# Fewer gathers ahead, a convolution with moving Toeplitz matrices, and expert weights read in place

## Chip, cores and metric

The kernel runs on eight cores of one Trainium2 chip. Every core holds all 32 batches of the activations and runs the same program, each on its own order of the batches. The metric is the device time in microseconds of the slowest core.

## The reference, cut to what matters

A decoder of four layers in f32 on 32 batches of 128 tokens with 128 channels. Each layer is an attention or mixer, a cross attention and a feed-forward part. Four parts bear on the change:

```python
# layer 0, text-vision block: a causal convolution over time, one kernel per channel
K = 2.0 * jnp.einsum('dn,dnl->dl', dC, powers).real
y = irfft(rfft(x, n=2 * L, axis=1) * rfft(K, n=2 * L).T[None], n=2 * L, axis=1)[:, :L] + x * D_skip
# layer 0, feed-forward: each token goes through the one of 8 experts that its gate chose
idx = jnp.argmax(gates, axis=1)
h = gelu(einsum('td,edf->etf', x, w1) + b1); y = einsum('etf,efd->etd', h, w2) + b2
out = take_along_axis(y, idx[None, :, None], axis=0)[0] * scores
# layer 1, mixer: the WKV recurrence over 128 steps, on k, v, r mixed from x and x shifted by a step
rwkv = sigmoid(r) * wkv(time_decay, time_first, k, v); return rwkv @ Wo.T
# layer 2, attention: its attention runs over the batch axis
```
Layer 1's feed-forward part chooses one of eight experts too, with relu. The layer normalization follows each part.

## The kernel before, in words

Twelve stages run one after another, each a block of instruction streams for PE, ACT, DVE, POOL and SP: 0 attention of layer 0, 1 text and vision (with the convolution, `s4d_convolve`, L3314), 2 `sorted_experts` as L0ffn (L1823), 3 `wkv_mix` (L2317), 4 cross attention L1x, 5 `sorted_experts` as L1ffn, 6 `batch_axis_attention` L2self (L1347), 7 cross attention L2x, 8 soft experts, 9 to 11 the attentions and experts of layer 3. In each stage SP first issues the loads of the stage that follows (`load_following`, L152).

**The convolution** works per channel: for each of 128 channels d, the stationary operand of one matmul is the channel's 128x128 Toeplitz matrix and the moving one is the activation of that channel, 32 columns for the 32 batches. 16 channels share a bank of PSUM, four banks take turns, and DVE copies each bank back into `Y` (L3343).

**The routed experts** sort the tokens by expert into 39 blocks of 128 tokens, each block with one expert. From positions of the tokens DVE and PE make, for every slot of a block, the row in `L0ffn_rows` (DRAM) that holds its token: `found`, then `source` (L2256 to L2258); `offset` is the place of each block's expert in the weights `W` (L2243). POOL gathers block k with an indirect DMA (L1954): 128 rows of 129 numbers. The gather of block k + LEAD waits for the statistics of block k, and LEAD gathers go first, all at once:

```python
for k in range(LEAD):
    gather(k)
for g in range(NGROUPS):
    for k in norm_group(g):
        if k + LEAD < BLOCKS:
            pool.wait_ge(R.stats_ready, k + 1)
            gather(k + LEAD)
    deviations(g)
```
PE runs one round per block k: transpose of block k+2 (`tp`, L2038), the products of block k+1 with the first matrix into `ph` (`up`, L2047), and those of block k with the second into `py` (`down`, L2054 the bias, L2057 the four products). ACT copies the transposed block and applies the function (L2098, L2112). DVE adds up the block, `z` (L2262), waits until PE has freed one of three buffers `ws`, reads the offset of block k+3 into a register and copies that expert's weights, both matrices, 1024 columns (L2132); then come the statistics (L2267), which release POOL's next gather, and the moments. When the stage is over its rows lie sorted in DRAM, and the next stage fetches them back into `X` by `place` (`fetch_rows`, L138, the gather is L144).

**The WKV stage** handles groups of four batches. POOL first fetches all 32 batches and then computes the shift of each group (L2378 to L2382); PE transposes group g+1 (L2392) after the products of group g with k, v and r (L2403, L2404), and later applies Wo (L2412); DVE does the scans and exponents (from L2498).

**The batch attention** fetches 12 batches, waits for the queries, and then in each group computes score products on POOL (L1415) and fetches the group three ahead.

## Time and profile before

| what | before |
|---|---|
| median of 3 runs | 2303.53 us (2299.93 to 2328.94) |
| the profiled execution | 2301.59 us |
| its span (slowest core, core 5) | 2299.9 us |
| spans of the eight cores | 2240.0 to 2299.9 us |
| mean granted clock of PE, core 5 | 0.718 |
| PE busy | 1541.1 us, 67% |
| DVE busy | 1370.7 us, 60% |
| POOL busy | 808.3 us, 35% |
| ACT busy | 729.1 us, 32% |

The profile is one execution, seen on core 5. Its span runs from the first to the last instruction; the execution's own time is 1.7 us longer. An averaged share tells little here, since the stages have different bounds; the stretches below are read one at a time. The clock is the share of full speed that PE was granted, 1.00 being the upper level (2.4 GHz) and 0.50 the lower (1.2 GHz).

### The profile page before, as it was taken

Reading aid. Unit: us, or ns where it says so; the run is one execution under the profiler, and the core shown is the slowest. Engines: PE = TensorE matmul, PEld = TensorE weight load, DVE = VectorE, ACT = ScalarE, POOL = GpSimd, SP = SyncE. Lnnn points to the kernel's source line nnn. Section 1 sums busy time; section 2 is a strip of 40 time slices with the busy share of each in tenths; the row PEclk is TensorE's granted clock in tenths of the full one; section 3 lists DMA queues with packets and bytes.
Section 4 is the critical chain, followed back from the end, with each engine's and each line's share of the span. In section 5 each row is a group of like instructions: output and inputs, shape, how many; then the busy total and the mean of one; then the engine's idle time right before and its main releaser. Section 6 shows DMA issues by size and latency. Waiting matters only on the chain. (4 is left out here: it accounts for less than half of the span.)

```text
span 2299.9 us, 34920 instructions; the slowest of 8 cores (2240.0 to 2299.9 us)
## 1 busy us (share of the span) xinstructions
PE 1541.1 (67%) x11980; PEld 1214.5 (53%) x11980; DVE 1370.7 (60%) x4717; ACT 729.1 (32%) x1895; POOL 808.3 (35%) x1117
## 2 busy tenths in 40 slices
PE   5989947777695763935538788774593125767668
PEld 4777734554484553922226666654592114646446
DVE  2577779999914644738963444446384964343342
ACT  2445533333303311623223333233370004322342
POOL 1699836666614423550121111111447510020200
PEclk9999956555657655977656777765795557878779
DMA  3000022200030044320002000009531001002000
GB/s 77 2 2 2 5 53 55 54 6 6 3 104 1 0 34 29 49 68 4 0 8 91 5 5 5 6 2 74 75 66 53 5 8 55 30 20 91 1 1 6
DMA packets 90240, 66.65 MB, mean 29 GB/s; under 512 B 28088, under 2 KB 84016, under 8 KB 89808
## 3 DMA queue, kind: packets, MB, share of 16 engines
q1 hardware_dynamic: 82016, 51.63, 12.4%
q0 software_dynamic: 5168, 11.91, 2.8%
q8 instruction: 98, 1.61, 0.3%
q10 hardware_dynamic: 2880, 0.86, 0.2%
q14 instruction: 78, 0.64, 0.1%
HBM read 52.55 MB, written 11.83 MB: 28 GB/s over the span
## 5 line engine op out<-in xcount | busy, mean ns | idle before, releaser
L439 POOL TENSOR_TENSOR L1x_ss<-L1x_ss,neghalf 128x2 f32<-128x2 f32 x32 | 22.6, 706 | 244.1 <-DVE L1x_ss L803 244.1
L3128 DVE MATCH_REPLACE8 topk_W<-topk_m,topk_W 128x120 f32<-128x120 f32 x384 | 98.4, 268 | 0.0
L1266 DVE TENSOR_REDUCE L0self_mpad<-L0self_bank 128x8 f32<-128x1024 f32 x64 | 75.4, 1219 | 30.4 <-PE L0self_bank L1095 30.4
L486 PE MATMUL L1x_bank<-L1x_q,L1x_k 32*120 32x128 f32 x1024 | 84.0, 313 | 0.0
L3125 DVE MAX8 topk_m<-topk_W 128x8 f32<-128x120 f32 x384 | 79.8, 271 | 0.0
L852 DVE COPY L1x_k<-L1x_bank 128x480 f32<-128x480 f32 x32 | 21.0, 657 | 98.0 <-PE L1x_bank L577 98.0
L1203 ACT ACTIVATE L0self_PT<-L0self_bank 128x1024 f32<-128x1024 f32 x64 | 65.5, 1024 | 42.7 <-PE L0self_bank L1110 42.7
L486 PEld LDWEIGHTS L1x_bank<-L1x_q,L1x_k 32*120 32x120 f32 x1024 | 70.5, 207 | 11.9 <-issue 7.6
L1110 PE MATMUL L0self_bank<-L0self_mT,L0self_sel 32*128 32x128 f32 x1024 | 75.9, 287 | 0.8 <-DVE L0self_mT L1281 0.4
L1110 PEld LDWEIGHTS L0self_bank<-L0self_mT,L0self_sel 32*128 32x128 f32 x1024 | 63.5, 190 | 14.2 <-DVE L0self_mT L1281 6.5
L3057 PE MATMUL topk_bank<-topk_wf,topk_cT 128*128 128x512 f32 x64 | 62.6, 1079 | 11.7 <-ACT topk_cT L3093 11.7
L682 ACT ACTIVATE L1x_oT<-L1x_bank 128x128 f32<-128x128 f32 x32 | 8.9, 278 | 184.5 <-PE L1x_bank L514 184.5
L666 ACT ACTIVATE L1x_PT<-L1x_bank 120x1024 f32<-120x1024 f32 x64 | 62.2, 1024 | 8.2 <-PE L1x_bank L486 8.2
L3050 PE MATMUL topk_bank<-topk_diag,topk_P 128*120 128x128 f32 x256 | 60.4, 410 | 5.4 <-POOL topk_diag L2988 5.4
L1954 POOL DMA_INDIRECT L0ffn_xb<-L0ffn_rows,L0ffn_source x39 | 38.2, 979 | 72.4 <-DVE L0ffn_source L2258 46.1
L1954 POOL DMA_INDIRECT L1ffn_xb<-L1ffn_rows,L1ffn_source x39 | 37.9, 971 | 73.1 <-DMA L1ffn_rows<-L1ffn_prob 42.8
L2412 PE MATMUL wkv_out_ps<-wkv_Wo,wkv_y 128*128 128x128 f32 x64 | 16.4, 438 | 69.9 <-DVE wkv_r L2542 65.2
L3081 ACT ACTIVATE topk_ex<-topk_S,topk_nmx 128x120 f32<-128x120 f32 x128 | 40.0, 382 | 61.2 <-DVE topk_nmx L3130 61.2
L3050 PEld LDWEIGHTS topk_bank<-topk_diag,topk_P 128*120 128x120 f32 x256 | 51.2, 291 | 11.8 <-POOL topk_diag L2988 6.7
L3336 PE MATMUL conv_ps<-Y,toeplitz 128*128 128x32 f32 x256 | 54.8, 401 | 1.5 <-PEq L64 1.5
L2993 POOL TENSOR_TENSOR topk_film<-topk_film,topk_bf 128x256 f32<-128x256 f32 x32 | 23.2, 725 | 92.3 <-ACT topk_film L3087 92.3
L3336 PEld LDWEIGHTS conv_ps<-Y,toeplitz 128*128 128x128 f32 x256 | 54.7, 333 | 1.7 <-issue 1.7
(839 smaller groups left out, 4953.5 us busy)
## 6 DMA issues: line engine op xcount, KB each, us to landing
toeplitz<-s4d_kernel SPq DMA_DIRECT2D x8, 1024.0 KB, 8.0
L2experts_table<-in_L_experts SPq DMA_DIRECT2D x8, 514.5 KB, 9.5
L3experts_table<-in_L_experts SPq DMA_DIRECT2D x8, 514.5 KB, 8.7
L0ffn_W<-in_L_experts_w SPq DMA_DIRECT2D x1, 4096.0 KB
L1ffn_W<-in_L_experts_w SPq DMA_DIRECT2D x1, 4096.0 KB
L0ffn_finished<-L0ffn_z SPq DMA_DIRECT2D x9, 256.0 KB
L1ffn_finished<-L1ffn_z SPq DMA_DIRECT2D x9, 256.0 KB
L0ffn_rows<-X SPq DMA_DIRECT2D x1, 2048.0 KB, 30.1
```

Of the source, the lines that this page charges most:

```text
L486: last = pe.matmul(scores[0:K, j, c * T:(c + 1) * T], k4[rows, c, :], q4[rows, c, :], start=True, stop=True)
L666: act.activation(PTs[p][:, own], scores[0:K, own].rearrange("k j (c t) -> k j c t", t=T), ACT.Exp, scale=scale).then_inc(pT_ready[half], 1)
L1110: last = pe.matmul(scores[:, j, c * T:(c + 1) * T], sel[rows(j), c, :], mT[half][rows(j), :], start=False, stop=True, skip_group_check=True)
L1203: act.activation(PTs[n % 2][:, own], scores[:, own, :].rearrange("k j (c t) -> k j c t", t=T), ACT.Exp, scale=-scale).then_inc(P_ready[hal ...
L1266: dve.tensor_reduce(mpad[half][:, own, 0:4], scores[:, own, :].rearrange("t j (c k) -> t j c k", k=T), AX.X, ALU.max).then_inc(max_ready[h ...
L1954: pool.indirect_dma_start(xb[:, k, :], None, rows, bass.IndirectOffsetOnAxis(ap=source[:, k:k + 1], axis=0)).then_inc(x_in[k % XS], 16)
L3050: last = pe.matmul(aT_ps, P[:, h, :], diag[:, h, :], start=h == 0, stop=h == H - 1)
L3057: pe.matmul(film_ps, cT[:], wf[:], start=True, stop=True).then_inc(R.film_psum, 1)
L3081: act.activation(ex[:, h, :], S[:, h, :], ACT.Exp, bias=nmx[:, h:h + 1], scale=scale).then_inc(R.exp_ready, 1)
L3125: dve.max(m8[:, q, h, :], src[:, h, :]).then_inc(R.sorted_, 1)
L3128: dve.match_replace(W[:, h, :], m8[:, q, h, :], src[:, h, :], TAKEN).then_inc(R.taken, 1)
L3336: last = pe.matmul(ps[c % LANES4][:, k % CH, :], toeplitz[:, k, :], Yd[:, k, :], start=True, stop=True)
```

## The change

Five things change.

1. `s4d_convolve`: the activation of a channel (32 columns) is the stationary operand, the channel's Toeplitz matrix (128 columns) the moving one. Channel i writes to one of four groups of 32 partitions, so the result has batches on partitions. ACT copies it from PSUM to `by_batch`, PE turns it back with transposes, DVE copies it into `Y`. Chunks have 16 channels; the transposes of chunk c-1 follow the products of chunk c.
2. `sorted_experts`: LEAD is 4, not 16.
3. `sorted_experts`: DVE copies only the first matrix, 512 columns. PE reads the offset of block k into a register and takes the second matrix from `W` itself. Each of the four products has a register instruction ahead of it.
4. `sorted_experts`: `found` and `source` come right after the lane marks, ahead of `past`, `owner`, `offset` and the first weights; `place` comes after the first weights.
5. `wkv_mix` and `batch_axis_attention`: POOL fetches 8 batches first and later ones a group at a time, and SP waits for the first group's rows before it issues the next stage's loads.

On PE in the convolution (ps: the products; turned_ps: the transposes), before:

```order
L3336 MATMUL conv_ps<-Y,toeplitz 128x32 x128
```
The same place now, its first rows:

```order
L3350 MATMUL conv_ps<-toeplitz,Y 32x128 x32
L3359 MATMUL conv_turned_ps<-ident,conv_by_batch 128x128 x4
L3350 MATMUL conv_ps<-toeplitz,Y 32x128 x16
L3359 MATMUL conv_turned_ps<-ident,conv_by_batch 128x128 x4
L3350 MATMUL conv_ps<-toeplitz,Y 32x128 x16
L3359 MATMUL conv_turned_ps<-ident,conv_by_batch 128x128 x4
```
The number of products is the same, 128; 32 transposes are new, and two chunks of products stand ahead of the first four.

On POOL in the first routed experts (xb: a block's rows; rs: the deviations of four blocks), before:

```order
L1954 DMA L0ffn_xb<-L0ffn_rows,L0ffn_source 128x129 x20
L1959 TENSOR_TENSOR L0ffn_rs<-L0ffn_ve,neghalf 128x4
L1954 DMA L0ffn_xb<-L0ffn_rows,L0ffn_source 128x129 x4
L1959 TENSOR_TENSOR L0ffn_rs<-L0ffn_ve,neghalf 128x4
L1954 DMA L0ffn_xb<-L0ffn_rows,L0ffn_source 128x129 x4
L1959 TENSOR_TENSOR L0ffn_rs<-L0ffn_ve,neghalf 128x4
```
And now:

```order
L1955 DMA L0ffn_xb<-L0ffn_rows,L0ffn_source 128x129 x8
L1960 TENSOR_TENSOR L0ffn_rs<-L0ffn_ve,neghalf 128x4
L1955 DMA L0ffn_xb<-L0ffn_rows,L0ffn_source 128x129 x4
L1960 TENSOR_TENSOR L0ffn_rs<-L0ffn_ve,neghalf 128x4
L1955 DMA L0ffn_xb<-L0ffn_rows,L0ffn_source 128x129 x4
L1960 TENSOR_TENSOR L0ffn_rs<-L0ffn_ve,neghalf 128x4
```
The first row counts the gathers issued at once and the four of the first group, each of which waits for a block: 16 + 4 before, 4 + 4 now. Every later gather stands twelve blocks nearer to its use.

On POOL in the WKV stage (X from finished: the fetched batches; rs, shift: a group's normalization), before:

```order
L144 DMA X<-L0ffn_finished,place 128x128 x32
L2378 TENSOR_TENSOR wkv_rs<-wkv_ve,neghalf 128x4
L2380 TENSOR_TENSOR wkv_shift<-wkv_mv,wkv_rs 128x4
L2382 TENSOR_SCALAR wkv_shift<-wkv_shift 128x4
L2378 TENSOR_TENSOR wkv_rs<-wkv_ve,neghalf 128x4
```
And now:

```order
L144 DMA X<-L0ffn_finished,place 128x128 x16
L2387 TENSOR_TENSOR wkv_rs<-wkv_ve,neghalf 128x4
L2389 TENSOR_TENSOR wkv_shift<-wkv_mv,wkv_rs 128x4
L2391 TENSOR_SCALAR wkv_shift<-wkv_shift 128x4
L144 DMA X<-L0ffn_finished,place 128x128 x4
L2387 TENSOR_TENSOR wkv_rs<-wkv_ve,neghalf 128x4
```
Half of the fetches moved behind the shifts, four behind each of the first four.

The diff:

```diff
--- before.py
+++ after.py
@@ -1400,20 +1400,21 @@
     with nc.Block() as block:
         @block.sync
         def _(sp):
+            core.wait_rows(sp, 0)
             core.load_following(sp)
 
         @block.gpsimd
         def _(pool):
-            core.fetch_rows(pool, range(3 * GR))
+            core.fetch_rows(pool, range(2 * GR))
             pool.wait_ge(q_ready, 1)
             for g in range(B // GR):
+                core.fetch_rows(pool, range((g + 2) * GR, min(B, (g + 3) * GR)))
                 pool.wait_ge(kv_ready, g + 1)
                 for j in BY_POOL:
                     if g:
 
                         pool.wait_ge(summed, OWN * (g - 1) + j + 1)
                     pool.tensor_tensor(score_products[j][:], heads(kv[:, g * GR:(g + 1) * GR, 0:D]), query(j, GR), ALU.mult).then_inc(pool_product, 1)
-                core.fetch_rows(pool, range((g + 3) * GR, min(B, (g + 4) * GR)))
             for i, j in enumerate(BY_POOL):
                 pool.wait_ge(exps, i + 1)
                 pool.tensor_tensor(value_products[i + 1][:], values, weights(j), ALU.mult).then_inc(pool_product, 1)
@@ -1833,7 +1834,7 @@
     GROUPS = B // GR
     NG = 4
     NGROUPS = -(-BLOCKS // NG)
-    LEAD = 16
+    LEAD = 4
     XS = 16
     XL = 3
     WL = 3
@@ -1890,7 +1891,7 @@
 
     xb, z = s.sb("xb", [128, BLOCKS, RW]), s.sb("z", [128, BLOCKS, D])
     xbT = s.lanes("xbT", [D, 128], n=XL)
-    ws = s.lanes("ws", [D, 2 * F], n=WL)
+    ws = s.lanes("ws", [D, F], n=WL)
     hT = s.lanes("hT", [128, F])
     st, mv = s.sb("st", [128, BLOCKS, 6]), s.sb("mv", [128, BLOCKS, 2])
     ve, rs = s.sb("ve", [128, BLOCKS]), s.sb("rs", [128, BLOCKS])
@@ -2048,17 +2049,19 @@
                 last.then_inc(R.h_psum, 1)
 
             def down(k):
+                w = pe.value_load(offset[0:1, k:k + 1], min_val=0, max_val=(E - 1) * 2 * F)
                 if k >= 2:
 
                     pe.wait_ge(R.z_ready, k - 1)
                 pe.matmul(py[k % 2][:, 0:D], hot_b[:, k:k + 1].to_broadcast([96, 128]), b2_parts[:], start=True, stop=False)
                 pe.wait_ge(R.h_ready, FC * (k + 1))
                 for f in range(FC):
-                    last = pe.matmul(py[k % 2][:, 0:D], hT[k % 2][:, f * 128:(f + 1) * 128], ws[k % WL][:, F + f * D:F + (f + 1) * D],
+                    last = pe.matmul(py[k % 2][:, 0:D], hT[k % 2][:, f * 128:(f + 1) * 128], W[:, bass.ds(w + F + f * D, D)],
                                      start=False, stop=f == FC - 1)
                 last.then_inc(R.y_psum, 1)
 
             pe.wait_ge(R.split, 4)
+            pe.wait_ge(R.offsets_ready, 1)
             turn_block(0)
             turn_block(1)
             up(0)
@@ -2129,7 +2132,7 @@
 
                     dve.wait_ge(R.y_psum, k - WL + 1)
                 w = dve.value_load(offset[0:1, k:k + 1], min_val=0, max_val=(E - 1) * 2 * F)
-                dve.tensor_copy(ws[k % WL][:], W[:, bass.ds(w, 2 * F)]).then_inc(R.w_ready, 1)
+                dve.tensor_copy(ws[k % WL][:], W[:, bass.ds(w, F)]).then_inc(R.w_ready, 1)
 
             def split_bias():
 
@@ -2235,8 +2238,10 @@
             link(dve.tensor_scalar(marked[:, :, 0, :], in_block[:], rows_from_one[:, 0:1], None, ALU.mult))
             for b in range(B):
                 dve.tensor_scalar(in_lane[:, b, :], lanes_b[:], lane[:, b:b + 1], None, ALU.is_equal).then_inc(R.in_lane_ready, 1)
-            dve.tensor_copy(core.place[:], pos[:]).then_inc(R.step, 1)
-            links[0] += 1
+            dve.wait_ge(R.index_psum, 1)
+            link(dve.tensor_scalar(found[:], sums[:, 0:BLOCKS], float(B), -float(B), ALU.mult, ALU.add))
+            link(dve.tensor_tensor(found[:], found[:], sums[:, BLOCKS:2 * BLOCKS], ALU.add))
+            dve.tensor_scalar(source[:], found[:], 0.0, None, ALU.max).then_inc(R.source_ready, 1)
 
             link(dve.tensor_tensor(past[:], numbers[:], ends[:].unsqueeze(1).to_broadcast([128, BLOCKS, E]), ALU.is_ge))
             link(dve.tensor_reduce(owner[:], past[:], AX.X, ALU.add))
@@ -2252,10 +2257,9 @@
             dve.wait_ge(R.offsets_ready, 1)
             for k in range(WL):
                 expert_weights(k)
-            dve.wait_ge(R.index_psum, 1)
-            link(dve.tensor_scalar(found[:], sums[:, 0:BLOCKS], float(B), -float(B), ALU.mult, ALU.add))
-            link(dve.tensor_tensor(found[:], found[:], sums[:, BLOCKS:2 * BLOCKS], ALU.add))
-            dve.tensor_scalar(source[:], found[:], 0.0, None, ALU.max).then_inc(R.source_ready, 1)
+            dve.tensor_copy(core.place[:], pos[:]).then_inc(R.step, 1)
+            links[0] += 1
+            dve.wait_ge(R.step, links[0])
 
             def add_up(k):
                 dve.wait_ge(R.y_psum, k + 1)
@@ -2363,6 +2367,7 @@
     with nc.Block() as block:
         @block.sync
         def _(sp):
+            core.wait_rows(sp, 0)
             core.load_following(sp)
 
         @block.gpsimd
@@ -2371,7 +2376,11 @@
                 pool.memset(xT[lane][:, :, 0:1], 0.0).then_inc(S_.starts_set, 1)
                 pool.memset(pp[lane][:, :, 0:1], START).then_inc(S_.starts_set, 1)
                 pool.memset(sums[lane][:, :, 0:1], 0.0).then_inc(S_.starts_set, 1)
-            core.fetch_rows(pool, range(B))
+            core.fetch_rows(pool, range(2 * GR))
+            if core.pending is not None:
+                for g in (2, 3):
+                    pool.wait_ge(S_.x_psum, g - 1)
+                    core.fetch_rows(pool, range(g * GR, (g + 1) * GR))
             for g in range(GROUPS):
 
                 at(pool, S_.var_eps, g)
@@ -2380,6 +2389,7 @@
                 pool.tensor_tensor(shift[:, g, :].unsqueeze(2), mv[:, g, :, 0:1], rs[:, g, :].unsqueeze(2), ALU.mult).then_inc(S_.mean_scaled, 1)
                 at(pool, S_.mean_scaled, g)
                 pool.tensor_scalar(shift[:, g, :], shift[:, g, :], -1.0, None, ALU.mult).then_inc(S_.shift_ready, 1)
+                core.fetch_rows(pool, range((g + 4) * GR, min(B, (g + 5) * GR)))
 
         @block.tensor
         def _(pe):
@@ -3315,10 +3325,13 @@
 
     nc = core.nc
     s = Scope(nc, "conv")
-    CH = 512 // B
-    LANES4 = 4
-    ps = [s.psum(f"ps{k}", [T, CH, B]) for k in range(LANES4)]
-    y_psum, y_stored = s.sem("y_psum"), s.sem("y_stored")
+    CH = 16
+    CHUNKS = D // CH
+    BUF = 4
+    by_batch = s.lanes("by_batch", [128, CH // 4, T])
+    ps = [s.psum(f"ps{k}", [128, CH // 4, T]) for k in range(BUF)]
+    turned_ps = [s.psum(f"turned_ps{k}", [T, CH // 4, 4, B]) for k in range(BUF)]
+    y_psum, y_read, turned, y_stored = s.sem("y_psum"), s.sem("y_read"), s.sem("turned"), s.sem("y_stored")
     Yd = Y[:].rearrange("t b d -> t d b")
     with nc.Block() as block:
         @block.sync
@@ -3328,20 +3341,45 @@
 
         @block.tensor
         def _(pe):
-            for c in range(D // CH):
-                if c >= LANES4:
-
-                    pe.wait_ge(y_stored, c - LANES4 + 1)
-                for k in range(c * CH, (c + 1) * CH):
-                    last = pe.matmul(ps[c % LANES4][:, k % CH, :], toeplitz[:, k, :], Yd[:, k, :], start=True, stop=True)
+            def convolve(c):
+                if c >= BUF:
+
+                    pe.wait_ge(y_read, c - BUF + 1)
+                for i in range(CH):
+                    d = c * CH + i
+                    last = pe.matmul(ps[c % BUF][i % 4 * B:(i % 4 + 1) * B, i // 4, :], Yd[:, d, :], toeplitz[:, d, :], start=True, stop=True)
                 last.then_inc(y_psum, 1)
+
+            def turn(c):
+                pe.wait_ge(y_read, c + 1)
+                if c >= BUF:
+
+                    pe.wait_ge(y_stored, c - BUF + 1)
+                for i in range(CH // 4):
+                    last = pe.transpose(turned_ps[c % BUF][:, i].rearrange("t j b -> t (j b)"), by_batch[c % 2][:, i, :], core.ident[:])
+                last.then_inc(turned, 1)
+
+            for c in range(CHUNKS + 1):
+                if c < CHUNKS:
+                    convolve(c)
+                if c:
+                    turn(c - 1)
+
+        @block.scalar
+        def _(act):
+            for c in range(CHUNKS):
+                act.wait_ge(y_psum, c + 1)
+                if c >= 2:
+
+                    act.wait_ge(turned, c - 1)
+                act.activation(by_batch[c % 2][:], ps[c % BUF][:], ACT.Copy).then_inc(y_read, 1)
 
         @block.vector
         def _(dve):
-            for c in range(D // CH):
-                dve.wait_ge(y_psum, c + 1)
-                dve.tensor_copy(Yd[:, c * CH:(c + 1) * CH, :], ps[c % LANES4][:]).then_inc(y_stored, 1)
-            dve.wait_ge(y_stored, D // CH)
+            for c in range(CHUNKS):
+                dve.wait_ge(turned, c + 1)
+                dve.tensor_copy(Yd[:, c * CH:(c + 1) * CH, :], turned_ps[c % BUF][:].rearrange("t i j b -> t (i j) b")).then_inc(y_stored, 1)
+            dve.wait_ge(y_stored, CHUNKS)
     s.close()
 
 
```

## Rows read from the trace of the kernel before

**Rows 1.** Windows, core 5: PE, PEld, DVE, ACT, POOL busy (records); clock, DMA share, GB/s
```profile
643.00:699.00 56.00, 54.68 (x256) 54.54 (x256) 8.16 (x8) 0.00 (x0) 0.00 (x0) 0.50 0.37 107
700.00:880.00 180.00, 108.62 (x474) 84.17 (x473) 108.69 (x401) 45.20 (x79) 68.09 (x69) 0.67 0.25 14
920.00:990.00 70.00, 69.71 (x624) 68.89 (x622) 55.78 (x179) 47.14 (x172) 32.98 (x30) 1.00 0.31 48
```
**Rows 2.** Timeline of PE, L1x and L2x: start, us, engine, line [idle <-releaser]
```profile
1322.31 1.94 PE L592 MATMUL L1x_bank<-L1x_PT,L1x_U 120*32 120x128 f32 x32
...
1905.16 1.08 PE L592 MATMUL L2x_bank<-L2x_PT,L2x_U 120*32 120x128 f32 x32
```
**Rows 3.** Timeline of PE in the WKV stage
```profile
1007.67 1.12 PE L2392 MATMUL wkv_x_ps<-ident,X 128*128 128x128 f32 x4 [17.79 <-DMA X<-L0ffn_finished,place]
...
1017.16 0.60 PE L2392 MATMUL wkv_x_ps<-ident,X 128*128 128x128 f32 x4
...
1083.55 0.70 PE L2392 MATMUL wkv_x_ps<-ident,X 128*128 128x128 f32 x4
1092.95 2.05 PE L2412 MATMUL wkv_out_ps<-wkv_Wo,wkv_y 128*128 128x128 f32 x8 [8.71 <-DVE wkv_r L2542]
```
**Rows 4.** Timeline of ACT in the WKV stage
```profile
1035.59 0.60 ACT L2437 ACTIVATE wkv_xT<-wkv_x_ps 128x512 f32<-128x512 f32 x1 [11.24 <-remote]
```
**Rows 5.** Timeline of DVE in the WKV stage, exponents of the second group
```profile
1043.99 1.37 DVE L2498 TENSOR_TENSOR_SCAN wkv_pp<-wkv_decays,wkv_k 128x128 f32<-128x128 f32 x4 [25.14 <-ACT wkv_k L2447]
```
**Rows 6.** Timeline of POOL in the WKV stage, shift of group 0
```profile
1078.41 0.63 POOL L2382 TENSOR_SCALAR wkv_shift<-wkv_shift 128x4 f32<-128x4 f32 x1
```
**Rows 7.** Timeline of POOL in the batch attention
```profile
1738.44 0.95 POOL L144 DMA_INDIRECT X<-L1ffn_finished,place  x1 [0.27 <-issue]
```
**Rows 8.** Timeline of PE in the batch attention
```profile
1740.95 1.12 PE L1431 MATMUL L2self_tp<-ident,X 128*128 128x128 f32 x4 [3.52 <-DMA X<-L1ffn_finished,place]
```
**Rows 9.** Timeline of DVE, first routed experts, around the indices
```profile
882.78 0.17 DVE L2238 CAST place<-L0ffn_pos 128x32 uint32<-128x32 f32 x1
...
888.32 0.18 DVE L2258 TENSOR_SCALAR L0ffn_source<-L0ffn_found 128x39 uint32<-128x39 f32 x1
```
**Rows 10.** Timeline of POOL, first routed experts, first and last gather of a row
```profile
889.44 1.24 POOL L1954 DMA_INDIRECT L0ffn_xb<-L0ffn_rows,L0ffn_source  x1 [46.10 <-DVE L0ffn_source L2258]
...
909.26 0.94 POOL L1954 DMA_INDIRECT L0ffn_xb<-L0ffn_rows,L0ffn_source  x1 [0.27 <-issue]
```
**Rows 11.** Timeline of PE, first routed experts, the first blocks
```profile
892.37 0.45 PE L2038 MATMUL L0ffn_tp<-ident,L0ffn_xb 128*128 128x128 f32 x1 [5.67 <-DMA L0ffn_xb<-L0ffn_rows,L0ffn_source]
...
898.25 1.35 PE L2057 MATMUL L0ffn_py<-L0ffn_ws,L0ffn_hT 128*128 128x128 f32 x8 [0.55 <-ACT L0ffn_hT L2112]
```
**Rows 12.** Timeline of DVE, first routed experts, the blocks' sums
```profile
905.31 0.35 DVE L2262 SCALAR_TENSOR_TENSOR L0ffn_z<-L0ffn_py,L0ffn_xb 128x128 f32<-128x128 f32 x1 [16.80 <-remote]
...
914.74 0.35 DVE L2262 SCALAR_TENSOR_TENSOR L0ffn_z<-L0ffn_py,L0ffn_xb 128x128 f32<-128x128 f32 x1 [7.35 <-remote]
...
964.53 0.35 DVE L2262 SCALAR_TENSOR_TENSOR L0ffn_z<-L0ffn_py,L0ffn_xb 128x128 f32<-128x128 f32 x1
965.27 0.69 DVE L2132 COPY L0ffn_ws<-L0ffn_W 128x1024 f32 x1 [0.38 <-issue]
965.88 0.29 DVE L2267 BATCH_NORM_STATS2 L0ffn_st<-L0ffn_z 128x6 f32<-128x128 f32 x1
...
989.92 0.35 DVE L2262 SCALAR_TENSOR_TENSOR L0ffn_z<-L0ffn_py,L0ffn_xb 128x128 f32<-128x128 f32 x1 [0.26 <-PE L0ffn_py L2057]
```
**Rows 13.** Timeline of POOL, second routed experts, first gather
```profile
1618.11 1.08 POOL L1954 DMA_INDIRECT L1ffn_xb<-L1ffn_rows,L1ffn_source  x1 [42.80 <-DMA L1ffn_rows<-L1ffn_prob]
```
**Rows 14.** Timeline of PE, second routed experts, first block
```profile
1634.51 1.59 PE L2057 MATMUL L1ffn_py<-L1ffn_ws,L1ffn_hT 128*128 128x128 f32 x8
```
**Rows 15.** Timeline of DVE, second routed experts, first and last sum
```profile
1642.19 0.35 DVE L2262 SCALAR_TENSOR_TENSOR L1ffn_z<-L1ffn_py,L1ffn_xb 128x128 f32<-128x128 f32 x1 [28.49 <-remote]
...
1722.18 0.35 DVE L2262 SCALAR_TENSOR_TENSOR L1ffn_z<-L1ffn_py,L1ffn_xb 128x128 f32<-128x128 f32 x1 [0.26 <-PE L1ffn_py L2057]
```

## Prediction

> **What bounds the kernel now.** I read the windows first: they show, for a stretch, what each engine did and which clock PE was granted. From 643 to 699 us PE alone works, 54.68 of 56 us, at clock 0.50 [rows 1]. That is the convolution, 256 matmul records, 213 ns each. From 920 to 990 us, in the steady part of the first routed experts, PE is busy for 69.71 of 70 us at clock 1.00, and DVE for 55.78 [rows 1]. So PE sets the end in both, and a change there counts fully. Then I read the time-ordered rows of each engine around the gathers. In the WKV stage DVE, which carries its chain, sits idle for 25.14 us before the second group's exponents [rows 5]; in the two routed-expert stages DVE sits idle before its first two sums, 16.80 and 7.35 us, and 28.49 us [rows 12, 15], the releaser given as remote or far away, while POOL issues one gather after another.
>
> **The convolution.** Removed: 54.7 us of PE [rows 1]. Added: 128 products with 32 stationary and 128 moving columns, in four column groups, 8 chunks of 16, and per chunk four transposes, one ACT copy and one DVE copy. The nearest row for such products is the attention's, 32 records with a 32-column result and 128 moving columns: 1.94 us cold and 1.08 us warm [rows 2]. The products leave 256 records, so 32 per chunk. Four transposes took 1.12 and 0.60 us [rows 3]. A chunk costs PE 1.08 + 0.60 = 1.7 us warm and 3.1 us cold; eight cost 13 and 25 us. ACT's copy of a chunk is a 128x512 copy of 0.60 us [rows 4], beside PE. I add 2 us for the last chunk's copy, transposes and DVE copy, and take 20 us of stage: 5 us of it cold. That is -34 us; -28 if all stays cold, as PE did before at full occupancy [rows 1], -38 if all is warm. Should the four column groups not run beside one another, the price per record is at most that of the old product, 54.7/256 = 0.21 us, and the stage is 54.7 + 9 us of transposes: +8 us.
>
> **The WKV stage.** Moved: of 32 gathers in a row, 16 stay in front (8 at once, 4 and 4 behind the first transposes), the others follow one group at a time; and SP starts the next stage's loads only when the first four rows are in. PE transposes group 0 at 1007.67 after 17.79 us of waiting and group 1 at 1017.16 [rows 3]. After that the six products of group 1 could start; instead ACT starts group 1's copy at 1035.59 after 11.24 us with a remote releaser [rows 4], and DVE reaches its exponents at 1043.99 [rows 5]. The stage's 32 gathers, 1.22 us each as in [rows 10], run from about 998 to 1037; in both expert stages the halts also end near the end of a burst (below). I read this as: engines halt while a long burst of gathers is under way, once they come to code they haven't got. With 16 gathers the burst ends near 1017, so exponents of group 1 start about 1022: 1017.2 + transposes 0.6, copy 0.6, two products cold of 2 us each. That is -21 us. Bounds: -10, if 16 in a row still bring one such halt (in the first expert stage 16 brought two, of 12 us together), and -26 if the first rows come 3.5 us earlier because SP waits. Is a later group late? Its gathers start when the shift of group g is ready, 1078.41 + 0.63 [rows 6], four take 4.9 us, and landing takes 2.5 more: 1086.5, where PE transposed that group at 1083.55 [rows 3]. PE's next work starts at 1092.95, after 8.71 us in which it waited for DVE [rows 3], so this costs nothing; if that cover were gone, 3 us for each of four groups, 12 us.
>
> **The batch attention.** The order of the gathers is the same but for group 2, which now follows the queries: 8 instead of 12 in the first row. A gather that started at 1738.44 released PE at 1740.95 [rows 7, 8], 2.5 us later. I take +1 us (-2 to +3): group 2's last gather starts 3 us later, POOL's work itself is unchanged.
>
> **The routed experts, twice.** (a) The source indices come before the owner search and the weights' copies: before, they wait from 882.78 to 888.50 [rows 9], now for PE's index sums and two short steps, till about 884.7: -3.8 us. In the second stage the first gather waits for a DMA of rows, not for the indices [rows 13]: nothing. (b) DVE's copy halves, from 0.69 [rows 12] to about 0.35; DVE isn't the bound, so this helps only by (d). (c) PE reads the second matrix in place. It adds a register load per block and one address step per product. DVE's row shows 0.38 us of such a load in front of its copy [rows 12]. In PE it stands behind the next block's products, which still run while it is fetched: 0, at most 0.38 x 39 x 2 = 30 us where PE is the bound; with the waits of (d) PE isn't. (d) **LEAD falls from 16 to 4, and with it the cover of a gather's whole latency.** Gather k+4 waits for the statistics of block k. The transpose of block k+4 opens PE's round k+2, ahead of the products of that round. Count from the moment block k is done on PE, which is when its sum starts on DVE: statistics end 1.64 us later (965.88 + 0.29 - 964.53, [rows 12]), less 0.35 by (b) is 1.3; POOL needs 0.27 [rows 10]; from a gather's start to PE is 2.5 [rows 7, 8] to 2.9 us (889.44 to 892.37, [rows 10, 11]). In all 4.2 us. Then PE's round of length R ends block k+2. Two blocks take R + 4.2, one P = (R + 4.2)/2. Warm, R is 2.0: 37 blocks in 75.2 us, 914.74 to 989.92 [rows 12], are 2.03 us each, with PE full [rows 1]. P = 3.1 us. At half clock R is 4.0: P = 4.1 us. PE now waits about 1 us a block, so I expect it at a mixed clock, as in the 180 us of the film stage, where it was 0.67 with PE busy for 60% [rows 1]; with 0.75, R = 2.7 and P = 3.4 us.
>
> First stage: block 0 is done at 898.25 + 1.35 = 899.6 [rows 11], now 895.8; block 38 follows 38 x 3.4 = 129 us later, at 1025, where the last sum stood at 989.92 [rows 12]: **+35 us**. The halts ahead of the sums at 905.31 and 914.74 are in the old time and not in the new one, since the burst goes with them: the gathers ran back to back from 889.44 to 910.2 [rows 10]. Second stage: 1634.51 + 1.59 = 1636.1 [rows 14], + 129 = 1765 against 1722.18 [rows 15]: **+43 us**.
> The Trainium skill, "DMA: Bandwidth & Descriptors" (Anatomy of one DMA, SWDGE), puts a GpSimd DMA at about 2.0 us plus bytes over 436e3; for the 66 KB of a gather an estimate from it is 2.15 us. By that P would be 0.2 us shorter and the sum 17 us lower; the rows above, 2.5 to 2.9 us, decide.
>
> **Sum.** 2301.6 (the profiled execution; the median of the runs is 2303.5, so the two stand for one another) - 34 - 21 + 1 + 35 + 43 = **2326 us**, 1.0% over the median. One measurement tells about 2% from no change.
>
> **Rivals.** *B, the gathers don't limit:* the chain of (d) is shorter than I read it, or PE's round isn't held by it, P stays 2.03 us; only the halts go. First stage 895.8 + 77 = 973, -17; second 1636.1 + 77 = 1714, -8. 2301.6 - 34 - 21 + 1 - 17 - 8 = 2223 us. For it: before, gathers were never late in the steady part. Against it: the four pieces of 4.2 us each have a row, and two rounds cover 4.0.
> *C, slower: PE's clock falls back because of the small waits.* The place is the block loop, the price P = 4.1 instead of 3.4: 895.8 + 156 - 989.9 = +62 and 1636.1 + 156 - 1722.2 = +70, in all 2380 us. It decides from a mean P of 3.7. For it: clock 0.67 where PE is 60% busy, 0.50 in the convolution [rows 1]. Against it: the waits are 1 us short.
> The Trainium skill, "TensorE: Matmul & The Clock Gate" (HAM oscillation), describes just such a loop, matmul bursts divided by DMA waits, that returns to the half rate each time; by that C would be the forecast and the time 2380 us. The trace has no loop with waits of 1 us, so I leave it as a rival.
> *D, the column groups don't overlap:* convolution +8 instead of -34: 2368 us. Against it: the attention's rows [rows 2].
> *E, the halts don't come from the bursts* and stay: WKV 0 instead of -21, the experts 914.74 - 899.6 = 15 and 1642.19 - 1636.1 = 6 us more: 2368 us. For it: I know no row that names their cause. Against it: the four shown (905.31, 914.74, 1035.59, 1642.19) end within 5 us of a burst's end, the last with 16 gathers from 1618.11 on.
>
> **How the numbers follow.** Forecast A 0.60, B 0.10, C 0.20, D 0.05, E 0.05. A's own range is 2295 to 2355 (P from 3.1 to 3.7, convolution and WKV at their bounds). B alone lies below 2257, 2% under the median: faster 0.10. Over 2350 lie C, D and E, 0.30, and 0.05 of A: slower 0.35. The rest, 0.55, is within 2%. The range goes from 2270 to 2382: it leaves out B and the far side of C.
>
> **What would show it.** Convolution from 643 to about 663 us, with PE records of 34 to 60 ns apiece. WKV's second exponents about 27 us after the stage's start instead of 47. In the experts, sums on DVE every 3.1 to 3.7 us, PE's transpose with an idle of about 1 us and the gather's DMA as its releaser, and no halts of 5 us. A PE idle ended by nothing but issue, in front of the second products, would mean that the register load isn't hidden; a period of 2.0 us would prove (d) wrong, one of 4 would be C.

## The result, and the profile after the change

The changed kernel takes 2359.18 us (median of 4 runs, 2352.01 to 2373.95) where the kernel before takes 2301.73 us beside it: ratio 1.0245, 95% interval 1.0202 to 1.0289. It is slower by 57 us; 24 were forecast. In some executions the cores of one die run at a lower clock and the time is some per cent longer, so every ratio here and below is made of the other executions alone. The cores of the profiled execution:

```profile
core 5: 2360.9 us, clock 0.728
...
die 0 (median of its cores): 2334.9 us, clock 0.746
die 1 (median of its cores): 2353.7 us, clock 0.733
```
Core 5 is the slowest in both, 61 us longer. The spans of die 0 grew by 88 us in the median; what die 1 got back and die 0 didn't is told below. For core 5, the starts of the first or last products of a part on PE, before and after, give this account (us, worked out from the line views; a minus is time gained in the stretch):

```
until the convolution                                  -3.7
convolution, to the first product of the film part    -38.5
film part, to L0ffn's router                           +0.9
L0ffn, router to the last product of block 38         +48.7
WKV stage, with the way to it                         -24.1
L1x attention                                          -2.6
L1ffn, router to the last product of block 38         +75.1
batch attention, with the way to it                    -0.5
the rest of layer 2, and layer 3                       +5.7
```

**The convolution**, on the timeline of PE and in the window of its stretch:

```profile
639.19 3.34 PE L3350 MATMUL conv_ps<-toeplitz,Y 128*32 128x128 f32 x64 [1.45 <-PEq L64]
...
653.83 1.54 PE L3359 MATMUL conv_turned_ps<-ident,conv_by_batch 128*128 128x128 f32 x8
657.45 1.20 PE L3454 MATMUL filmffn_py<-filmffn_bf,filmffn_w 128*128 128x1 f32 x8 [2.08 <-PEq L64]
```
```profile
639.00:655.00 16.00, 15.77 (x287) 13.16 (x288) 6.75 (x7) 5.81 (x8) 0.00 (x0) 0.82 0.62 124
```
18.3 us to the next part's first product instead of 56.8. The first 64 records took 3.34 us, 52 ns each, where the attention's rows had 34 to 61 [rows 2]: the four column groups run beside one another. The granted clock is 0.82 in the mean: 0.51 in the first 3 us, 1.00 in the next 3, and 0.81 in the last 7. The old form stood at 0.50 throughout, with PE as busy [rows 1].

**The experts.** One pair of blocks in L0ffn: DVE's sum and statistics, POOL's gather, PE's transpose.

```profile
876.89 0.35 DVE L2266 SCALAR_TENSOR_TENSOR L0ffn_z<-L0ffn_py,L0ffn_xb 128x128 f32<-128x128 f32 x1 [3.02 <-PE L0ffn_py L2059]
...
878.03 0.29 DVE L2271 BATCH_NORM_STATS2 L0ffn_st<-L0ffn_z 128x6 f32<-128x128 f32 x1
...
884.88 0.35 DVE L2266 SCALAR_TENSOR_TENSOR L0ffn_z<-L0ffn_py,L0ffn_xb 128x128 f32<-128x128 f32 x1 [3.91 <-PE L0ffn_py L2059]
```
```profile
878.60 0.95 POOL L1955 DMA_INDIRECT L0ffn_xb<-L0ffn_rows,L0ffn_source  x1 [3.71 <-DVE L0ffn_st L2271]
...
893.12 1.00 POOL L1955 DMA_INDIRECT L0ffn_xb<-L0ffn_rows,L0ffn_source  x1 [3.58 <-DVE L0ffn_st L2271]
```
```profile
881.13 0.48 PE L2039 MATMUL L0ffn_tp<-ident,L0ffn_xb 128*128 128x128 f32 x1 [2.27 <-DMA L0ffn_xb<-L0ffn_rows,L0ffn_source]
...
896.47 0.33 PE L2039 MATMUL L0ffn_tp<-ident,L0ffn_xb 128*128 128x128 f32 x1 [3.01 <-DMA L0ffn_xb<-L0ffn_rows,L0ffn_source]
```
The sum at 876.89 is followed by its statistics, 878.32, and POOL's gather at 878.60; PE, idle, gets the block at 881.13, 2.53 us later; the sum two blocks on stands at 884.88. Two blocks took 8.0 us where they took 4.0 before. The gather of 893.12 took 3.35 us to PE. On the page DVE's wait for the second products has grown to more than a third of each stage, and POOL now waits for the statistics:

```profile
L1955 POOL DMA_INDIRECT L0ffn_xb<-L0ffn_rows,L0ffn_source x39 | 39.0, 1000 | 137.1 <-DVE L0ffn_st L2271 94.4
...
L2266 DVE SCALAR_TENSOR_TENSOR L0ffn_z<-L0ffn_py,L0ffn_xb 128x128 f32<-128x128 f32 x39 | 13.7, 351 | 80.4 <-PE L0ffn_py L2059 80.4
```
From the first sum to the last on core 5 it is 142.0 us in L0ffn (3.74 a block) and 151.9 us in L1ffn (4.00 a block). Over the timelines of all blocks of core 5 the pieces are, in L0ffn and L1ffn: sum to the end of the statistics 1.33 and 1.33 us, gap on POOL 0.27 and 0.27, start of the gather to the transpose 3.35 and 3.59, transpose to the sum two blocks on 2.69 and 2.93. Half the sums, 3.82 and 4.06, agree with the periods. PE's clock in these loops is 0.91 and 0.80:

```profile
860.00:980.00 120.00, 78.33 (x577) 73.86 (x578) 45.42 (x163) 45.18 (x160) 40.70 (x41) 0.91 0.14 32
```
```profile
1640.00:1770.00 130.00, 87.84 (x568) 83.10 (x567) 45.75 (x165) 50.59 (x159) 39.77 (x40) 0.80 0.19 48
```

**WKV.** The second exponents on DVE and the first transposes on PE, against [rows 3, 5]:

```profile
1011.10 1.11 PE L2402 MATMUL wkv_x_ps<-ident,X 128*128 128x128 f32 x4 [13.75 <-DMA X<-L0ffn_finished,place]
```
```profile
1027.30 1.37 DVE L2508 TENSOR_TENSOR_SCAN wkv_pp<-wkv_decays,wkv_k 128x128 f32<-128x128 f32 x4 [5.03 <-ACT wkv_k L2457]
```
16.2 us from the one to the other, and 36.3 before; the wait is 5.03 us instead of 25.14.

**L1ffn's start**, on POOL and PE, against [rows 13]:

```profile
1610.66 1.08 POOL L1955 DMA_INDIRECT L1ffn_xb<-L1ffn_rows,L1ffn_source  x1 [54.56 <-DMA L1ffn_rows<-L1ffn_prob]
```
```profile
1616.16 0.45 PE L2039 MATMUL L1ffn_tp<-ident,L1ffn_xb 128*128 128x128 f32 x1 [21.87 <-DMA L1ffn_xb<-L1ffn_rows,L1ffn_source]
1620.13 0.47 PE L2039 MATMUL L1ffn_tp<-ident,L1ffn_xb 128*128 128x128 f32 x1 [3.52 <-DMA L1ffn_xb<-L1ffn_rows,L1ffn_source]
```
POOL waits 54.56 us for the rows' last DMA, 11.8 us more than before. From the router to the first products with the first matrix it is 75.3 us, and 65.6 before. The rows are written by SP's DMAs. The first of them landed after 30.2 us where it took 24.0, the last was issued 37.0 us after the router instead of 29.2, and landed after 27.8 us instead of 23.8.

### The profile page after: what moved, and what is told of

It reads as the page before. It is cut to its first block and busy times, and to the rows that moved or that the text cites. A ratio compares the mean times of both kernels' runs of the same rounds, so it can differ in the third digit from the quotient of the medians.

```text
span 2360.9 us, 35555 instructions; the slowest of 8 cores (2326.1 to 2360.9 us)
## 1 busy us (share of the span) xinstructions
PE 1535.2 (65%) x12012; PEld 1201.8 (51%) x12012; DVE 1356.5 (57%) x4717; ACT 738.5 (31%) x1903; POOL 810.0 (34%) x1117
## 5 line engine op out<-in xcount | busy, mean ns | idle before, releaser
L2266 DVE SCALAR_TENSOR_TENSOR L1ffn_z<-L1ffn_py,L1ffn_xb 128x128 f32<-128x128 f32 x39 | 13.7, 351 | 113.9 <-PE L1ffn_py L2059 113.9
L2039 PE MATMUL L1ffn_tp<-ident,L1ffn_xb 128*128 128x128 f32 x39 | 14.3, 366 | 72.8 <-DMA L1ffn_xb<-L1ffn_rows,L1ffn_source 72.7
L2266 DVE SCALAR_TENSOR_TENSOR L0ffn_z<-L0ffn_py,L0ffn_xb 128x128 f32<-128x128 f32 x39 | 13.7, 351 | 80.4 <-PE L0ffn_py L2059 80.4
L3060 PEld LDWEIGHTS topk_bank<-topk_diag,topk_P 128*120 128x120 f32 x256 | 51.2, 291 | 11.8 <-POOL topk_diag L2998 6.7
L2059 PE MATMUL L1ffn_py<-L1ffn_W,L1ffn_hT 128*128 x312 | 55.2, 333 | 0.3 <-ACT L1ffn_hT L2115 0.3
```

Of the source, the lines that this page charges most:

```text
L2059: last = pe.matmul(py[k % 2][:, 0:D], hT[k % 2][:, f * 128:(f + 1) * 128], W[:, bass.ds(w + F + f * D, D)], start=False, stop=f == FC - 1)
L3060: last = pe.matmul(aT_ps, P[:, h, :], diag[:, h, :], start=h == 0, stop=h == H - 1)
```

## Experiments

The twelve kernels below were timed in three groups, each beside the kernel before. Its median differs from group to group (2305, 2294 and 2290 us), so kernels of different groups are compared by their ratios. Theory T: with LEAD 4 a gather's latency stands in the block loop, in the sum (statistics + gap + latency + PE's round)/(LEAD - 2) as long as this is over PE's own 2.0 us. Theory H: a long burst of gathers halts the other engines. Rival U: what PE has to do for the read in place lengthens its round. In the tables "blocks" is the stretch between the first and the last product with the first matrix.

**LEAD alone, from 4 to 16, 8 and 6 in the changed kernel:**

```diff
-    LEAD = 4
+    LEAD = 16
```


> The changed kernel with LEAD back at 16, all else as changed. Theory T (a gather's latency is no longer covered: per pair of blocks 1.3 + 0.27 + 3.35 + 2.7 us in L0ffn, P 3.74, and P 4.00 in L1ffn): the period falls back to 2.0 us, 65 and 74 us less from first to last sum, about 2222 us; if the burst of 16 gathers brings the halts ahead of the first sums back (theory H), 14 and 6 us more, about 2240 us, and the halts are seen only with this LEAD. Rival U (the register load and the four register instructions per block on PE are what lengthen the round): the period stays near 3.7 to 4 us and the time near 2359 us.

> The changed kernel with LEAD 8. T: a gather has six rounds of PE for 1.6 + 3.4 us plus its own round, (1.6 + 3.4 + 2.7)/6 = 1.3 us, under PE's 2.0: period 2.0 us, and no halts as the burst is only 8 long: about 2220 us, 15 to 20 us under LEAD 16 if H holds, the same as LEAD 16 if it doesn't. U: 2359 us.

> The changed kernel with LEAD 6. T: (1.6 + 3.4 + 2.7)/4 = 1.9 us against PE's 2.0: just covered, with some late gathers behind the stores of finished rows; period 2.05 to 2.2 us, about 2225 to 2235 us. If a gather's latency under load is more like 5 us: period 2.3, 2245 us. U: 2359 us.

Measured, against the kernel before: LEAD 16 2244.06 us, ratio 0.9719 (0.9657 to 0.9782); LEAD 8 2238.82 us, 0.9714 (0.9645 to 0.9783); LEAD 6 2233.25 us, 0.9693 (0.9647 to 0.9739). Against the changed kernel's 1.0245 all three take back about 120 us; U is out. The three times are not told apart, so the 15 to 20 us that H expected between LEAD 16 and LEAD 8 don't show in them. The stretches of the blocks in L0ffn, cores 0 to 7, are:

```
before   87.1  86.6  79.1  79.2  92.3  93.4  92.0  93.1
LEAD 16  78.7  78.5  91.9  92.3  91.3  92.3  93.5  92.3
LEAD  8  78.5  78.7  78.6  78.6  80.4  82.7  78.8  79.9
LEAD  6  82.8  81.3  86.2  87.3  86.4  83.5  85.9  85.0
LEAD  4 145.2 143.5 143.9 148.0 144.9 146.0 151.0 138.9
```
With 16 gathers in a row cores 4 to 7 take 13 to 15 us more than cores 0 and 1, in halts ahead of their first sums; with 8 they take at most 4 us more. The 13 us of cores 2 and 3 with LEAD 16 are something else, and so are the 8 us of cores 0 and 1 in the kernel before. They have no halt, PE is busy throughout, and its granted clock is 0.81, at 2.40 us a block. Cores 2 and 0 with LEAD 16:

```profile
870.00:910.00 40.00, 40.00 (x303) 39.66 (x302) 23.66 (x87) 23.80 (x85) 23.92 (x24) 0.81 0.34 54
```
```profile
870.00:910.00 40.00, 40.00 (x361) 39.77 (x361) 28.77 (x105) 27.79 (x100) 20.47 (x21) 1.00 0.32 61
```
First sum of core 5 with LEAD 16, and the last gather of its first row; then the first sum with LEAD 8:

```profile
861.14 0.35 DVE L2266 SCALAR_TENSOR_TENSOR L0ffn_z<-L0ffn_py,L0ffn_xb 128x128 f32<-128x128 f32 x1 [18.86 <-remote]
```
```profile
857.12 0.94 POOL L1955 DMA_INDIRECT L0ffn_xb<-L0ffn_rows,L0ffn_source  x1 [0.27 <-issue]
```
```profile
858.87 0.35 DVE L2266 SCALAR_TENSOR_TENSOR L0ffn_z<-L0ffn_py,L0ffn_xb 128x128 f32<-128x128 f32 x1 [9.90 <-remote]
```
The first products with the first matrix stood at 843.6 and 850.9 in the two executions: the sum followed after 17.5 us with LEAD 16 and after 8.0 us with LEAD 8. LEAD 6 is at the edge that T puts at 1.9 us: most blocks at 2.0 us, a few late ones. In L1ffn with LEAD 8 cores 4 and 5 took 86.1 and 83.7 us where the others took 78 to 79, without one long halt; the cause stays open.

**LEAD 4 alone in the kernel before:**

```diff
-    LEAD = 16
+    LEAD = 4
```


> The kernel before with LEAD 4 alone. T: statistics come 0.35 us later than in the changed kernel (the copy of both matrices), so P = (1.65 + 0.27 + 3.4 + 2.7)/2 = 4.0 in L0ffn and 4.2 in L1ffn: +58 us and +74 us, about 2430 us. If LEAD costs less than T says and the rest of the change costs something (U): about 2340 us.

2431.58 us, ratio 1.0557 (1.0487 to 1.0627). T's 2430 came out, with the periods 3.96 and 3.98 us (mean of the cores) where it had 4.0 and 4.2; the change as a whole is at 1.0245 because its other parts give back 0.031, about 72 us.

**The new convolution alone:** `s4d_convolve` of the changed kernel in the kernel before.

> The kernel before with the new convolution alone. Mechanism as forecast (column groups overlap, PE warm after the first two chunks): the stretch from the first product to the film stage 18 us instead of 57 us, 38.5 us less: about 2264 us. Rival (it only shifts a wait into the film stage or the experts): less than 20 us gained.

2260.25 us beside 2293.78, ratio 0.9867 (0.9800 to 0.9934), that is 15 to 46 us; the forecast 38.5 lie in it. The stretch is 17.9 us on core 5 (17.3 to 22.4 over the cores). Most of the gain stays; whether all of it does, the interval doesn't tell.

**PE's read in place undone, at LEAD 8:**

```diff
-                w = pe.value_load(offset[0:1, k:k + 1], min_val=0, max_val=(E - 1) * 2 * F)
...
-                    last = pe.matmul(..., W[:, bass.ds(w + F + f * D, D)],
+                    last = pe.matmul(..., ws[k % WL][:, F + f * D:F + (f + 1) * D],
...
-                dve.tensor_copy(ws[k % WL][:], W[:, bass.ds(w, F)]).then_inc(R.w_ready, 1)
+                dve.tensor_copy(ws[k % WL][:], W[:, bass.ds(w, 2 * F)]).then_inc(R.w_ready, 1)
```


> The changed kernel with LEAD 8, and DVE copying both matrices again (PE reads no register). If the register load on PE is hidden behind the next block's products and DVE isn't the bound, the period stays 2.0 us on both sides: same time as LEAD 8 alone, 2239 us, within 5 us. If the load costs PE up to 0.38 us a block: up to 30 us faster. If DVE's copy matters at LEAD 8: slower.

Only two executions can be compared, 2208.85 and 2216.60 us, about 0.966 of the kernel before: by time it is not told apart from LEAD 8, and a few us either way stay possible. The steady period is 2.0 us with both forms, so the register load is hidden. In the profiled execution cores 4 and 5 ran their first 20 blocks at 2.40 us instead. PE was busy throughout, at a granted clock between the two levels:

```profile
862.00:882.00 20.00, 20.00 (x152) 19.80 (x152) 13.38 (x39) 11.74 (x42) 9.90 (x10) 0.81 0.15 30
```
2.40 x 0.81 is 1.94, close to the warm round: the clock alone makes these blocks longer.

**WKV's fetches at once, at LEAD 8:**

```diff
-            core.wait_rows(sp, 0)
...
-            core.fetch_rows(pool, range(2 * GR))
...
+            core.fetch_rows(pool, range(B))
...
-                core.fetch_rows(pool, range((g + 4) * GR, min(B, (g + 5) * GR)))
```


> The changed kernel with LEAD 8, and the WKV stage fetching its 32 batches at once as before, SP not waiting. Theory H (a long burst of gathers halts the other engines): the stage is 17 to 22 us longer on the cores that halt (165 to 170 us instead of 147), about 2258 us; on a core without a halt only the later first rows count. Rival (the 25 us came from where the stage stood after the experts before): 147 us on all cores, 2239 us.

2242.51 us, ratio 0.9789 (0.9720 to 0.9859): the time alone tells nothing against LEAD 8. The WKV stage, first transpose to last product with Wo, cores 0 to 7:

```
before                  147.4 147.0 147.5 147.5 164.5 169.6 157.7 168.4
LEAD 8                  146.9 147.0 147.0 146.9 149.5 149.4 147.0 149.4
LEAD 8, fetched at once 146.8 146.9 146.9 146.6 155.0 165.9 160.9 167.9
```
The halts came back where they were, on the cores of die 1. The second exponents on DVE of core 0, and of core 5:

```profile
964.95 1.37 DVE L2502 TENSOR_TENSOR_SCAN wkv_pp<-wkv_decays,wkv_k 128x128 f32<-128x128 f32 x4 [2.46 <-ACT wkv_k L2451]
```
```profile
986.54 1.37 DVE L2502 TENSOR_TENSOR_SCAN wkv_pp<-wkv_decays,wkv_k 128x128 f32<-128x128 f32 x4 [21.68 <-ACT wkv_k L2451]
```
Core 0 fetches the same 32 batches in one row without a halt. So the burst is needed for the halt, and isn't enough; what else it takes stays open. SP's wait was undone with it and isn't told apart.

**The batch attention's old order, at LEAD 8:** `fetch_rows(range(3 * GR))` first, later groups three ahead, behind the products.

> The changed kernel with LEAD 8, and the batch attention's fetches ordered as before (12 first, then the group three ahead after the products); SP still waits for its first rows. If the new order costs what the stage's 137 us against 133 us say: 4 us less than LEAD 8 alone, about 2235 us; else the same.

Two executions can be compared, 2222.03 and 2235.93 us, about 0.973 of the kernel before; they don't tell 4 us. The stage took 137.8 us in the mean of the cores, 138.1 with LEAD 8 alone, 132.4 before. The order is not what costs the 4 us of this stage; SP's wait for the rows was left in, and is not told apart.

**The stores last, LEAD 4:**

```diff
-                sp.wait_ge(R.normed, k[-1] + 1)
+                sp.wait_ge(R.normed, BLOCKS)
```


> The changed kernel (LEAD 4), but SP stores the experts' finished rows only when all 39 blocks are done. If these stores are what makes a gather's latency 3.35 us on average instead of the 2.5 to 2.7 us of the fast ones: latency 2.7 to 2.8 us, the stretch of 38 blocks about 11 us shorter per stage (135 us instead of 146 on core 5 in L0ffn), and the way to the next stage some 8 to 12 us longer, so the whole is read by stretches. If the second half of the latency is the other cores' traffic: no change in the blocks.

2338.32 us, ratio 1.0220 (1.0165 to 1.0275); against the changed kernel's 1.0245 that is not told apart, as expected of the whole. Gather to transpose is 3.06 and 3.11 us in the two stages (mean of the cores) where it was 3.34 and 3.42, the period 3.53 and 3.51 against 3.74 and 3.79; the blocks take 137.6 and 135.9 us instead of 145.2 and 146.8, and the way to the next stage is 6 to 7 us longer each time. So the stores of finished rows make up 0.3 us of the latency, half of what was expected. The landing times of L0ffn's gathers, which don't hold the time that a landed block waits for a busy PE, in the changed kernel (core 5) and with the stores last (core 3):

```profile
DMA to landing us min/median/max: 2.5/2.7/4.8
```
```profile
DMA to landing us min/median/max: 2.5/2.7/4.7
```
The typical latency in L0ffn is as forecast. What was not is its mean as PE sees it: the tail, up to 4.8 us, and blocks that have landed while PE is in the round before. In L1ffn of the changed kernel (core 5) the gathers are slower, 2.9 us in the median and 9.4 at most.

**Filler products, LEAD 4:**

```diff
                 down(k)
+                for _ in range(4):
+                    pe.matmul(sums[:, 0:128], core.ident[:], core.ident[:], start=True, stop=True)
```


> The changed kernel (LEAD 4) with four more 128x128 products per block on PE, their result unused, behind those of the second matrix; they fill PE's waits. If a part of the period is PE's clock falling in those waits: PE's round from the late transpose to the block's end falls from 2.69 us (L0ffn) and 2.93 us (L1ffn) to the warm 2.27 us, 8 and 12 us less: about 2339 us. If the clock costs nothing, or the filler stands in the way: 2359 us or more.

2337.79 us, ratio 1.0234 (1.0177 to 1.0291): against 1.0245 nothing that the measurement tells, where 20 us were expected. From 860 to 980 us the clock of core 5 is 0.99, where it was 0.91 without the filler:

```profile
860.00:980.00 120.00, 101.70 (x857) 97.37 (x857) 46.58 (x168) 46.58 (x165) 41.09 (x41) 0.99 0.17 34
```
Core 5 gained most. From the first sum to the last the clock rose from 0.90 to 0.94 in L0ffn and from 0.88 to 0.98 in L1ffn in the mean of the cores. PE's round fell from 2.66 to 2.46 us (L0ffn, mean of the cores) and from 2.70 to 2.35 (L1ffn), and yet the period stayed at 3.74 in L0ffn and went from 3.79 to 3.63 in L1ffn, 7 us of blocks. In L0ffn gather to transpose grew by 0.09 us at the same time, about as much as half the round's gain. On core 5 alone the periods fell from 3.74 and 4.00 us to 3.61 in both stages. So the clock is a small part of the period in the mean, and a larger one where it was lowest, at 0.80. How much the clock gave and how much the filler took isn't separated.

**Gathers released by PE, at LEAD 4 and at LEAD 6:**

```diff
-                        pool.wait_ge(R.stats_ready, k + 1)
+                        pool.wait_ge(R.y_psum, k + 1)
```


> The changed kernel (LEAD 4) with the gather of block k+4 released by PE's last product of block k instead of DVE's statistics of it. The chain theory T: 1.33 us less per pair of blocks, 0.66 us per block, 25 us less per stage, about 2309 us. If something else than this chain sets the period (U, or the DMA's throughput): no change, 2359 us.

> LEAD 6 and the gathers released by PE's last product. T: (0.27 + 3.4 + 2.7)/4 = 1.6 us under PE's 2.0 us leaves room for late ones: period 2.0 to 2.1 us, blocks 79 to 82 us a stage where LEAD 6 had 83 to 87; 2225 to 2232 us.

LEAD 4: 2274.78 us, ratio 0.9955 (0.9919 to 0.9991), 0.029 or 66 us under the changed kernel for one semaphore; the blocks take 112.1 and 112.2 us instead of 145.2 and 146.8, which is 68. The period is 2.86 and 2.89 us. Of the 0.9 us, 0.67 are the 1.33 us up to the end of the statistics (sum, load of the offset, copy of the weights, statistics) as T has it, 0.1 to 0.2 the shorter round and the rest the latency (3.21 and 3.31). One pair, on DVE, POOL and PE of core 4:

```profile
877.27 0.35 DVE L2266 SCALAR_TENSOR_TENSOR L0ffn_z<-L0ffn_py,L0ffn_xb 128x128 f32<-128x128 f32 x1 [1.57 <-PE L0ffn_py L2059]
...
882.61 0.35 DVE L2266 SCALAR_TENSOR_TENSOR L0ffn_z<-L0ffn_py,L0ffn_xb 128x128 f32<-128x128 f32 x1 [1.52 <-PE L0ffn_py L2059]
```
```profile
877.53 1.02 POOL L1955 DMA_INDIRECT L0ffn_xb<-L0ffn_rows,L0ffn_source  x1 [0.92 <-PE L0ffn_py L2059]
```
```profile
880.34 0.33 PE L2039 MATMUL L0ffn_tp<-ident,L0ffn_xb 128*128 128x128 f32 x1 [1.10 <-DMA L0ffn_xb<-L0ffn_rows,L0ffn_source]
```
The gather starts 0.26 us after the sum's start, not 1.71, PE's wait is 1.10 us, not 2.27, and two blocks take 5.3 us. LEAD 6 with it: 2228.73 us, ratio 0.9768 (0.9689 to 0.9847), blocks 78.6 to 86.4 us in L0ffn, 82 in the mean; not told apart from LEAD 6 or 8. Each of LEAD 6, 8 and 16 beats both kernels; among them none is told to be the best.

## Why the prediction was wrong

**The loop was right, one of its terms too small.** Step (d) of the prediction is the one that failed, in the size of its latency. Of the terms that it added for two blocks, statistics 1.3 us came out as 1.33, POOL's gap 0.27 as 0.27, PE's round 2.7 as 2.69 and 2.93. The gather, 2.6 us taken from 2.5 to 2.9 [rows 7, 8, 10, 11], came out as 3.35 and 3.59. These rows were gathers at a stage's start, before the core stores finished rows. In the loop they meet the stores of finished rows (0.3 us, by the run with the stores last), a tail of slow transfers, and PE still in its round for every other block. So P is 3.74 and 4.00 and not 3.4: 13 and 23 us more. About 2 us of each are rounding, as (2.7 + 4.2)/2 is 3.45. That PE's round fitted is luck: the prediction had stretched 2.0 us by a clock of 0.75, and the clock was 0.91 and 0.80; but from the late transpose to the sum it is 2.27 us even at full clock (880.34 to 882.61 above), and longer where PE waits again on the way. L0ffn cost +48.7 us, not +35, L1ffn +75.1, not +43.

**L1ffn's first rows weren't in the sum.** 9.7 us of these 75 lie ahead of the first block: the rows that each core writes reach DRAM later, with transfers that take longer from the first one on. The step said that the indices' order gains nothing there, which holds, but took the DMA that it waits for as fixed. In the mean of the cores the stretch is 66 us before, 74 in the changed kernel, and 66 to 79 in the other kernels. The cores come to the stage closer together now, within 15 us and not 49, and so write at the same time; but with 18 and 22 us between them two kernels had 67 and 66 us. What makes it longer stays open; it wasn't tried by itself.

**Convolution: right, a little low.** -38.5 us for -34. Products and transposes took 16.2 us (639.19 to 655.37) where 20 were taken; PE was at the lower level for 3 us, not 5.

**WKV: right on core 5, for a reason that holds half.** -24.1 us with the way to the stage, for -21. The halt went with the burst and returns with it. That the engines halt when they come to code they haven't got was tried by no run. And only the cores of die 1 had the halt; on die 0 nothing was gained, and as the metric is the slowest core, only core 5's gain counted. For the same reason the cost on die 0, 88 us, isn't seen in the time.

**Indices, copies, batch attention.** Router to first products in L0ffn 49.3 and 45.4 us: -3.9 for -3.8. The read in place costs PE nothing that the runs show. The batch attention: -1.4 us on core 5, +4 in the mean of the cores, for +1.

**The rivals.** B (2.03 us a block) fell with every run at LEAD 4. D and E had named the time nearest to the measured one, 2368 us, and neither happened: D fell with the convolution's stretch, E with cores 4 to 7 at LEAD 16 against 8, and with the WKV stage. C, with 2380 us, had nearly the period that came, and by the sign that the prediction set, a mean P from 3.7 on, it would have been C. But the cause is another: PE's clock was 0.91 and 0.80 in the loops, not 0.50, and filling the waits took at most 0.16 us off the mean period, while the earlier release took off 0.9. The loop that the Trainium skill describes in "TensorE: Matmul & The Clock Gate" (HAM oscillation) returns to the half rate over DMA waits of about 3 to 5 us, so the prediction applied it to shorter ones. Here PE waits 1 to 4 us, mostly 2 to 3, about once in 8 us, and the mean clock stayed at 0.91 and 0.80. The estimate from "DMA: Bandwidth & Descriptors" of the Trainium skill, 2.15 us, lies under the fastest gather of the changed kernel, 2.5 us to landing, and missed further than the rows did.

## What to carry to other kernels

A prefetch's lead has to be counted in rounds of the loop from the event that releases the transfer to the round that uses it; here LEAD 4 is a lead of two rounds, 4.0 us against 4.2 us and more, and each missing 0.1 us counts once in every pair of blocks, 38 times over the two stages. Take the latency from transfers inside a loop under load, with its tail, and not from a first one; and release the transfer by the earliest event there is, for the statistics in the chain cost 1.33 us a pair and nothing needed them there. Read all cores: a gain that only the slowest ones can have hides what the others pay.

## What the runs showed of the hardware

- The other engines halt during or just after 16 to 32 gathers in a row, by no semaphore that the trace shows. In L0ffn (16 in a row) it met cores 4 to 7 alone, 13 to 15 us together, and in the WKV stage (32 in a row) the same four, 8 to 23 us. In L1ffn with LEAD 16 shorter halts met cores of die 0 too (ACT idle 4.9 and 6.4 us on cores 2 and 3). Eight in a row cost at most 4 us in L0ffn.
- The same products at the same full occupancy were granted clock 0.50 as 128x32 (56 us long), and as 32x128 0.51 for 3 us, then between 0.81 and 1.00.
- In the experts a fully busy PE was granted 0.81 on two neighbouring cores at a time while others stood at 1.00: cores 0 and 1 of the kernel before for 20 blocks, cores 2 and 3 with LEAD 16 for nearly all, cores 4 and 5 with both matrices copied for 20. No trace shows the cause.
- A gather of 66 KB lands in 2.5 us at best, 2.7 in the median and 4.8 at worst in L0ffn of the changed kernel (core 5); in L1ffn 2.7, 2.9 and 9.4.
